# A router on one core: logits in four column strips, row transposes moved into the shared blocks

## The chip, the cores and the metric

The kernel runs on one core of one Trainium2 chip, as one launch. The metric is the device time of the program in microseconds (us), taken as the median of several runs.

## The reference

Two layers work on `x` of 8 x 256 x 512 in float32: a GRU feeding a causal attention, and a second attention feeding a mixture of experts. All but the last is untouched here. What the last computes, cut to what matters:

```python
# x: 2048 tokens x 512; E = 16 experts of inner size 352, top 4; two shared experts
logits = x @ gate_w.T                                   # 2048 x 16
grouped = logits.reshape(T, N_GROUP, E // N_GROUP)      # 4 groups of 4
_, group_idx = jax.lax.top_k(grouped.max(axis=-1), TOPK_GROUP)
...
logits = jnp.where(keep[..., None], grouped, 0.0).reshape(T, E)
topk_w, topk_ids = jax.lax.top_k(jax.nn.softmax(logits, axis=-1), TOP_K)
combine = jnp.zeros((T, E), x.dtype).at[rows, topk_ids].add(topk_w * SCALE)
...
out = sum over experts e of combine[:, e] * (silu_and_mul(x @ w_gate_up[e]) @ w_down[e])
out = out + silu_and_mul(x @ shared_gate_up) @ shared_down
```

The router's matrix product is in float32; the experts' products run as three products of a split into two reduced-precision parts.

## The kernel before

The program runs in stages: GRU, first attention, second attention, and then `share_and_route` and `routed_experts`, each a block in which every engine has its own instruction list, ordered by semaphores. The change lies in `share_and_route`.

It starts with the second attention's output in on-chip memory as `seqT`: 128 partitions hold 512 features in four pieces of 128 (index `k`), for 2048 tokens in the free dimension (view `xT`). Tokens count as 16 row tiles of 128 (`TILES`), and as 8 blocks of 256 (`NB`, `TILE`) for the two shared experts.

- **Logits (L2079).** TensorE multiplies, for each row tile `i` and piece `k`, the tokens as stationary operand (128 x 128) by the gate matrix `gw` as the moving one (16 columns), into `ps_m`, so tokens lie on partitions. In the trace each float32 product is two records. VectorE copies the result at L2038 and ranks the four groups (`route_groups`, L1931 to L1942).
- **Row turns (L2087).** The routed stage gathers tokens by rows from `x_rows` in device memory, so the 16 row tiles are transposed by TensorE, four 128 x 128 transposes each, into two alternating PSUM banks `ps_x`, copied by ScalarE into two alternating buffers `rows_sb` (L1882), and stored by a transfer that SP issues (L1791). Turn `i` waits for the copy of row `i - 2`, and the copy of row `i` waits for the store of row `i - 2`.
- **Blocks (`block_of`).** For each block, six chunks `c` (two shared experts of three chunks of the inner dimension) of `gate_up` (L1647) go into three PSUM banks `ps_gu`; ScalarE takes silu of a chunk (L1873), VectorE multiplies (L1917), ScalarE casts the first part (L1875), VectorE forms the rest (L1919); then six `down` products (L1658), and VectorE adds into `x1` (L1926). The splits of the next block's input are `x_hi` (ScalarE) and `x_lo` (VectorE, L1909).
- **Routing between chunks.** VectorE's list interleaves the chunks of blocks 0 to 2 with the softmax, the ranking of experts (`route_rank`, four times five operations of 1.2 us), the slots (`route_slots`) and the lists; TensorE counts positions after block 1. GpSimd then writes the slot list with 64 indirect transfers, and SP loads it back for the gathers.
- **SP's order.** `gw`; the first shared expert's weights (two halves, L1632); zero fills of `x_rows` and `sums` (L1782) and the empty slot list; then a wait for the first expert; the second expert's two halves; the 16 row stores, each waiting for its copy; the stores of the sums per block; later the loads of the routed experts.

TensorE's list is thus strictly: all logits, all 16 row turns, block 0 to 7. ScalarE's is: `x_hi(0)`, all 16 row copies, the chunks. TensorE waits for the first expert's weights ahead of chunk 0 of block 0 and for the second's ahead of chunk 3.

Of the kernel before, what the change touches and what calls it, by code (L numbers as in the profile page):

```python
# [17 lines left out]
P = 128  # L18
B, T, D = 8, 256, 512
N = B * T  # L20
KC = D // P
HD = 16
PAD = 32
# [14 lines left out]
E, TOPK, GROUPS, TOPG, RSCALE = 16, 4, 4, 2, 16.0  # L38
# [7 lines left out]
TILES = N // P  # L46
# [16 lines left out]
def wait(engine, sem, count):  # L63

    if not (isinstance(count, int) and count <= 0):
        engine.wait_ge(sem, count)  # L66
# [1569 lines left out]
def split_products(hi, lo, x_hi, x_lo):  # L1636

    return ((hi, x_hi), (hi, x_lo), (lo, x_hi))


def gate_up(pe, into, m, w, x_hi, x_lo):

    r0, rows = ICH[m]
    for half, off in enumerate((r0, I + r0)):
        for k in range(KC):
            for n, (a, b) in enumerate(split_products(w.gu_hi, w.gu_lo, x_hi, x_lo)):
                mm = pe.matmul(into[0:rows, half * TILE:(half + 1) * TILE], a[:, k, off:off + rows], b[:, k, :],  # L1647
                               start=(k == 0 and n == 0), stop=(k == KC - 1 and n == 2))
    return mm
# [60 lines left out]
def share_and_route(nc, seqT, x1, gate_wT, w_split, x_rows, sums, slot_list, s):  # L1710
# [3 lines left out]
    C = SHARED * NCH  # L1714
    POOL_SETUP = 15
    PEELED = 3
    MAXTILES = N // RTILE
    SLOTS = E // RING
    with ExitStack() as ctx:  # L1719
        def sb(name, shape, dt=F32):  # L1720
            return ctx.enter_context(nc.sbuf_tensor(name, shape, dt))

        def sem(name):
            return ctx.enter_context(nc.semaphore("h_" + name))

        xT = seqT[:, :].rearrange("p (k n) -> p k n", k=KC)
        gw = sb("gw", [P, KC, E])
        used = [0]

        def room(*shape):  # L1730
            size = int(np.prod(shape))
            part = s.stage[:, used[0]:used[0] + size]
            used[0] += size
            names = "abc"[:len(shape)]
            return part.rearrange(f"p ({' '.join(names)}) -> p {' '.join(names)}", **dict(zip(names[1:], shape[1:])))\
                if len(shape) > 1 else part

        rows_sb, zeros = [room(D) for _ in range(2)], room(D)
# [5 lines left out]
        e_eq = s.stage[:, used[0]:used[0] + 4 * E * E].rearrange("p (i a b) -> p i a b", i=4, a=E)  # L1744
        used[0] += 4 * E * E
        logits, before = room(TILES, E), room(E, E)
        begun = s.stage[0:1, begun_at:begun_at + NT * E].rearrange("p (t e) -> p t e", e=E)
        beyond = s.stage[0:1, begun_at:begun_at + NT * SLOTS].rearrange("p (t j) -> p t j", j=SLOTS)
        some, order, begin, have, which = (sb(n, [1, E]) for n in ("some", "order", "begin", "have", "which"))
# [5 lines left out]
        counts, tiles_of, start = (sb(n, [P, E]) for n in ("counts", "tiles_of", "start"))  # L1755
        full, limit = sb("full", [P, E, MAXTILES]), sb("limit", [P, MAXTILES])
        tile_no, limit_slot = sb("tile_no", [1, NT]), sb("limit_slot", [1, SLOTS])
# [7 lines left out]
        s_gw, s_id, s_lg, s_rows, s_rows_out = (sem(n) for n in ("gw", "id", "lg", "rows", "rows_out"))  # L1765
        s_rows_st = [sem("rows_st0"), sem("rows_st1")]
# [93 lines left out]
        @block.scalar  # L1860
        def _(act):
            def x_hi(b):

                wait(act, s_gu, C * b)
                nc.scalar.copy(s.x_hi[:], xT[:, :, bass.ds(b * TILE, TILE)]).then_inc(s_xhi, 1)

            def chunk(b, c):
                n, m = C * b + c, c % NCH
                act.wait_ge(s_gu, n + 1)

                wait(act, s_hlo, n - 2)
                rows = ICH[m][1]
                nc.scalar.activation(s.act_g[0:rows, m, :], s.ps_gu[m][0:rows, 0:TILE], ACT.Silu).then_inc(s_silu, 1)  # L1873
                act.wait_ge(s_hid, n + 1)
                nc.scalar.copy(s.hid_hi[0:rows, c, :], s.act_g[0:rows, m, :]).then_inc(s_hhi, 1)  # L1875

            x_hi(0)

            for i in range(TILES):
                act.wait_ge(s_rows, i + 1)  # L1880
                wait(act, s_rows_st[i % 2], 16 * (i // 2))
                nc.scalar.copy(rows_sb[i % 2][:], s.ps_x[i % 2][:]).then_inc(s_rows_out, 1)  # L1882
            for b in range(PEELED):
                for c in range(C):
                    chunk(b, c)
                    if b == 0 and c == NCH:
                        act.wait_ge(s_ex, 1)
                        nc.scalar.activation(ex[:], ex[:], ACT.Exp).then_inc(s_ex, 1)
                x_hi(b + 1)
            with act.Fori(PEELED, NB - 1) as b:  # L1890
                for c in range(C):
                    chunk(b, c)
                x_hi(b + 1)
            for c in range(C):
                chunk(NB - 1, c)

        @block.vector
        def _(dve):
            done = [0]

            def then(ins):

                done[0] += 1
                ins.then_inc(s_route, 1)
                dve.wait_ge(s_route, done[0])
# [128 lines left out]

            x_lo(0)
            dve.wait_ge(s_id, POOL_SETUP)
            dve.wait_ge(s_lg, 1)
            then(nc.vector.tensor_copy(logits[:], s.ps_m[:, 0:TILES * E].rearrange("p (i e) -> p i e", e=E)))  # L2038
            route_groups()
            for c in range(C):  # L2040
                chunk(0, c)
# [22 lines left out]
            accumulate(2)  # L2064
            with dve.Fori(PEELED, NB - 1) as b:
                for c in range(C):
# [7 lines left out]
        @block.tensor  # L2074
        def _(pe):
            pe.wait_ge(s_gw, 16)
            for i in range(TILES):
                for k in range(KC):
                    mm = pe.matmul(s.ps_m[:, i * E:(i + 1) * E], xT[:, k, i * P:(i + 1) * P], gw[:, k, :],  # L2079
                                   start=(k == 0), stop=(k == KC - 1))  # L2080
            mm.then_inc(s_lg, 1)

            pe.wait_ge(s_id, POOL_SETUP)
            for i in range(TILES):
                wait(pe, s_rows_out, i - 1)
                for c in range(KC):
                    mm = pe.transpose(s.ps_x[i % 2][:, c * P:(c + 1) * P], xT[:, c, i * P:(i + 1) * P], s.ident[:])  # L2087
                mm.then_inc(s_rows, 1)

            def block_of(b):  # L2090
                pe.wait_ge(s_xlo, b + 1)
                for c in range(C):
                    h, m = divmod(c, NCH)
                    if isinstance(b, int) and b == 0 and m == 0:
                        pe.wait_ge(s.s_ld, 16 * EXPERT_LOADS * (h + 1))

                    wait(pe, s_hid, C * b + (c - 2))
                    gate_up(pe, s.ps_gu[m], m, s.w[h], s.x_hi, s.x_lo).then_inc(s_gu, 1)
                for c in range(C):
                    h, m = divmod(c, NCH)  # L2100
                    pe.wait_ge(s_hlo, C * b + (c + 1))
                    for j in range(SUB):
                        if c == 0:

                            wait(pe, s_acc, SUB * b + (j - 1))
                        mm = down(pe, s.ps_y[j], m, j, s.w[h], s.hid_hi[:, c, :], s.hid_lo[:, c, :], c == 0, c == C - 1)
                        if c == C - 1:
                            mm.then_inc(s_y, 1)
                    if isinstance(b, int) and b == NB - 1 and c == NCH - 1:
                        mm.then_inc(s_free, 1)  # L2110

            def positions():

                pe.wait_ge(s_chosen, 1)
                pos, counted = s.ps_m[:, 0:TILES * E], s.ps_m[:, TILES * E:TILES * E + E]
                pe.matmul(pos, earlier[:], chosen[:].rearrange("p i e -> p (i e)"), start=True, stop=True,
                          skip_group_check=True)
                for i in range(TILES - 1):
                    later = TILES - 1 - i
                    pe.matmul(s.ps_m[:, (i + 1) * E:TILES * E].rearrange("p (i e) -> p i e", e=E), ones[:],  # L2120
                              chosen[:, i, None, :].broadcast_to((P, later, E)), start=False, stop=True,
                              skip_group_check=True)
                for i in range(TILES):
                    mm = pe.matmul(counted, ones[:], chosen[:, i, :], start=(i == 0), stop=(i == TILES - 1),
                                   skip_group_check=True)
                mm.then_inc(s_pos, 1)

            block_of(0)
            block_of(1)
            positions()  # L2130
            block_of(2)
            with pe.Fori(PEELED, NB - 1) as b:
                block_of(b)
            block_of(NB - 1)
# [298 lines left out]
```

## Time and profile before

| | |
|---|---|
| median of 3 runs | 2972.92 us (2970.41 to 2973.86) |
| profiled execution | 2976.54 us, span 2974.8 us |
| TensorE busy in that span | 2694.2 us (91%), mean granted clock 0.813 |
| VectorE, ScalarE, GpSimd busy | 1584.1, 1146.5, 929.7 us |
| `share_and_route` in the span | about 2077 to 2369 us |
| `routed_experts` | about 2369 us to the end |

Times in the rows count from the start of the profiled span. PE is TensorE's products, PEld its weight loads, DVE is VectorE, ACT ScalarE, POOL GpSimd, SP the engine that issues most transfers. A clock of 1.00 is 2.4 GHz, 0.50 is 1.2 GHz.

### The profile page before, as it was taken

What the parts mean: (1) busy time and instruction counts of PE and PEld (TensorE: products, weight loads), DVE (VectorE), ACT (ScalarE), POOL (GpSimd) and SP (SyncE); (2) the same over time, 40 slices, a digit from 0 to 9 for tenths busy, and PEclk for the clock granted to TensorE, in tenths of its full rate; (3) what the DMA queues carried; (4) which work ended last, traced back from release to release, by engine and by line L of the source; (5) the groups of instructions that cost most, each with busy time, mean ns of one, the idle gap of its engine ahead of it and who ended that gap; (6) DMA issues with size and microseconds to landing.
All of it is one profiled execution on the core that took longest, in us unless ns stands there. A gap on an engine that the chain in (4) does not pass through costs nothing. (4 is left out here: it accounts for less than half of the span.)

```text
span 2974.8 us, 102408 instructions
## 1 busy us (share of the span) xinstructions
PE 2694.2 (91%) x37928; PEld 2053.2 (69%) x37929; DVE 1584.1 (53%) x6674; ACT 1146.5 (39%) x3371; POOL 929.7 (31%) x2015
## 2 busy tenths in 40 slices
PE   6999999999999789989749999998889899999875
PEld 3489999999999766666513333332879799999875
DVE  4367777777777554445366766674272233333322
ACT  3244444444444344444315666666212111111110
POOL 0044444444444432332231221210007133334322
PEclk9955555555555699999969999999789899999987
DMA  3133434333333322222143443340400356566786
GB/s 142 43 136 135 144 134 151 135 143 143 135 143 135 108 77 72 65 58 75 34 89 64 83 86 75 69 81 18 177 15 22 140 145 142 140 190 141 230 306 163
DMA packets 114993, 341.02 MB, mean 115 GB/s; under 512 B 22177, under 2 KB 52641, under 8 KB 107121
## 3 DMA queue, kind: packets, MB, share of 16 engines
q1 hardware_dynamic: 94064, 291.60, 30.7%
q0 software_dynamic: 19744, 41.50, 7.5%
q10 hardware_dynamic: 1056, 6.29, 0.5%
q8 instruction: 71, 1.16, 0.2%
q14 instruction: 58, 0.47, 0.1%
HBM read 207.50 MB, written 135.23 MB: 115 GB/s over the span
## 5 line engine op out<-in xcount | busy, mean ns | idle before, releaser
L1478 DVE TENSOR_REDUCE neg_max<-c_s 128x1 f32<-128x512 f32 x512 | 317.5, 682 | 131.1 <-PE c_s L1546 130.2
L1422 ACT ACTIVATE w_stage<-c_t 128x512 f32<-128x512 f32 x512 | 281.2, 597 | 163.0 <-PE c_t L1555 158.2
L506 PE MATMUL ps_n<-h,w_hi 128*128 128x16 f16 x4096 | 331.6, 174 | 0.7 <-issue 0.7
L502 PE MATMUL ps_r<-h,w_lo 128*128 128x8 f16 x4096 | 332.0, 169 | 0.0
L502 PE MATMUL ps_n<-h,w_lo 128*128 128x8 f16 x4096 | 326.8, 168 | 0.0
L506 PE MATMUL ps_z<-h,w_hi 128*128 128x16 f16 x4096 | 317.9, 174 | 0.0
L506 PE MATMUL ps_r<-h,w_hi 128*128 128x16 f16 x4096 | 314.3, 174 | 0.0
L502 PE MATMUL ps_z<-h,w_lo 128*128 128x8 f16 x4096 | 313.1, 168 | 0.0
L502 PEld LDWEIGHTS ps_r<-h,w_lo 128*128 128x128 f16 x4096 | 262.8, 105 | 2.6
L506 PEld LDWEIGHTS ps_n<-h,w_hi 128*128 128x128 f16 x4096 | 262.7, 104 | 0.7 <-issue 0.7
L502 PEld LDWEIGHTS ps_n<-h,w_lo 128*128 128x128 f16 x4096 | 262.8, 104 | 0.0
L506 PEld LDWEIGHTS ps_r<-h,w_hi 128*128 128x128 f16 x4096 | 262.7, 104 | 0.0
L269 POOL COPY seqT<-h 128x16 f32 (+1 forms) x512 | 118.3, 231 | 458.8 <-DVE h L437 458.8
L2314 PE MATMUL e_gu<-ring,x_hi 128*128 x952 | 256.0, 331 | 3.6 <-issue 1.8
L506 PEld LDWEIGHTS ps_z<-h,w_hi 128*128 128x128 f16 x4096 | 256.6, 104 | 0.0
L502 PEld LDWEIGHTS ps_z<-h,w_lo 128*128 128x128 f16 x4096 | 256.6, 104 | 0.0
L2206 POOL DMA_INDIRECT sums<-seqT,slots x79 | 125.1, 1583 | 363.1 <-DMA sums<-seqT,slots 248.1
L330 ACT ACTIVATE r<-r_sum 128x16 f32<-128x16 f32 x512 | 110.4, 216 | 329.4 <-DVE r_sum L408 329.4
L1546 PE MATMUL c_s<-k_st,q_st 99*128 99x512 bf16 x512 | 202.4, 398 | 35.8 <-DMA k_st<-key_bias 23.0
L277 POOL TENSOR_TENSOR wi_hi<-wi_hi,wi_lo 128x306 fp32r<-128x306 f32 x256 | 213.8, 835 | 1.1
L1555 PE MATMUL c_t<-q_st,k_st 102*128 102x512 bf16 x512 | 196.4, 386 | 16.7 <-ACT w_stage L1422 6.8
L2227 ACT ACTIVATE act_g<-e_gu 128x352 f32<-128x352 f32 x79 | 36.7, 464 | 432.5 <-PE e_gu L2314 432.5
(311 smaller groups left out, 6924.9 us busy)
## 6 DMA issues: line engine op xcount, KB each, us to landing
ring<-w_split SPq DMA_DIRECT2D x36, 2176.0 KB, 12.1
wi_hi<-w_all SPq DMA_DIRECT2D x64, 612.0 KB, 3.8
w_split<-wi_lo SPq DMA_DIRECT2D x64, 612.0 KB, 3.1
w_split<-wi_hi SPq DMA_DIRECT2D x64, 612.0 KB, 3.3
q_st<-q_parts SPq DMA_DIRECT2D x128, 128.0 KB, 2.9
q_parts<-parts SPq DMA_DIRECT2D x32, 192.0 KB, 2.7
q_st<-q_parts SPq DMA_DIRECT2D x32, 192.0 KB, 3.1
q_parts<-parts SPq DMA_DIRECT2D x16, 384.0 KB, 2.6
```

Of the source, the lines that this page charges most:

```text
L269: pool.tensor_copy(state(t, a), h32[a][:])
L277: pool.tensor_tensor(e_raw[q][:, cols].bitcast(F32R), e_raw[q][:, cols], e_hi[q][:, cols], ALU.subtract)\
L330: nc.scalar.activation(to[a][:], of[a][:], ACT.Sigmoid, scale=1 / WSCALE).then_inc(done[a], 1)
L502: pe.matmul(gate_view(g, c // HC)[:, c % HC, 0, :], w_lo[:, k, cols(g, c)], h16[:, k, 0, :], start=False, stop=False, skip_group_check=True)
L506: return pe.matmul(gate_view(g, c // HC)[:, c % HC, :, :], w_hi[:, k, cols(g, c)], h16[:, k, :, :], start=False, stop=last, skip_group_che ...
L1422: nc.scalar.activation(probs[4 * (k % 2) + i][:], ps_t[i % 2][:], ACT.Exp).then_inc(s_exp, 1)
L1478: nc.vector.tensor_reduce(neg_max[l % 2][:, i:i + 1], ps_s[RING[i]][:], AX_X, ALU.max, negate=True)\
L1546: pe.matmul(ps_s[RING[i]][:], q_st[q][0:MROW, h, a * P:(a + 1) * P], k_st[q][0:MROW, h, :], start=True, stop=True).then_inc(s_s, 1)
L1555: pe.matmul(ps_t[i % 2][:], k_st[q][:, h, k * P:(k + 1) * P], q_st[q][:, h, :], start=True, stop=True).then_inc(s_t, 1)
L2206: pool.indirect_dma_start(sums, bass.IndirectOffsetOnAxis(ap=s.slots[:, t, 0:1], axis=0), y_sb[t % 2], None, compute_op=ALU.add).then_inc( ...
L2227: nc.scalar.activation(act[q][:, 0:I], ps_g[q][:, 0:I], ACT.Silu).then_inc(s_silu, 1)
L2314: mm = pe.matmul(into[:, 0:I], a, b, start=(k == 0 and n == 0), stop=(k == KC - 1 and n == 2))
```

## The change

The gate matrix, padded on the host from 16 to 32 columns (`PAD`), becomes the stationary operand. The four quarters of the tokens (512 each, `j`) are the moving ones, and each goes into a strip of 32 partitions of one PSUM bank, `ps_gu[0]`; `k` is the outer loop. The logits then lie with experts on partitions. ScalarE copies them to `gateT`, TensorE turns them in four 128 x 128 transposes into `ps_m`, and VectorE copies them from there. Of the row turns, six (`FIRST`) stay ahead of the blocks; the turned logits come between the first and the second. The other ten go into blocks 0 and 1: TensorE turns one row after each of the first ten `gate_up` chunks, and ScalarE copies it between that chunk's silu and its cast.

```diff
     PEELED = 3
+    FIRST = 6
...
-        gw = sb("gw", [P, KC, E])
+        gw = sb("gw", [P, KC, PAD])
...
+        gateT = sb("gateT", [P, 512])
...
+            def rows_out(i):
+                act.wait_ge(s_rows, i + 1)
+                wait(act, s_rows_st[i % 2], 16 * (i // 2))
+                nc.scalar.copy(rows_sb[i % 2][:], s.ps_x[i % 2][:]).then_inc(s_rows_out, 1)
+
             def chunk(b, c):
...
                 nc.scalar.activation(s.act_g[0:rows, m, :], s.ps_gu[m][0:rows, 0:TILE], ACT.Silu).then_inc(s_silu, 1)
+                if isinstance(b, int) and FIRST + n < TILES:
+                    rows_out(FIRST + n)
                 act.wait_ge(s_hid, n + 1)
                 nc.scalar.copy(s.hid_hi[0:rows, c, :], s.act_g[0:rows, m, :]).then_inc(s_hhi, 1)
 
             x_hi(0)
-
-            for i in range(TILES):
-                act.wait_ge(s_rows, i + 1)
-                wait(act, s_rows_st[i % 2], 16 * (i // 2))
-                nc.scalar.copy(rows_sb[i % 2][:], s.ps_x[i % 2][:]).then_inc(s_rows_out, 1)
+            act.wait_ge(s_lg, 1)
+            nc.scalar.copy(gateT[:], s.ps_gu[0][:]).then_inc(s_gw, 1)
+            for i in range(FIRST):
+                rows_out(i)
...
-            dve.wait_ge(s_lg, 1)
-            then(nc.vector.tensor_copy(logits[:], s.ps_m[:, 0:TILES * E].rearrange("p (i e) -> p i e", e=E)))
+            dve.wait_ge(s_lg, 2)
+            turned = s.ps_m[:].rearrange("p (c j e) -> p j c e", c=4, j=4)[:, :, :, 0:E]
+            then(nc.vector.tensor_copy(logits[:].rearrange("p (j c) e -> p j c e", j=4), turned))
...
-            for i in range(TILES):
-                for k in range(KC):
-                    mm = pe.matmul(s.ps_m[:, i * E:(i + 1) * E], xT[:, k, i * P:(i + 1) * P], gw[:, k, :],
-                                   start=(k == 0), stop=(k == KC - 1))
+            for k in range(KC):
+                for j in range(4):
+                    mm = pe.matmul(s.ps_gu[0][PAD * j:PAD * j + PAD, :], gw[:, k, :], xT[:, k, 512 * j:512 * (j + 1)],
+                                   start=(k == 0), stop=(k == KC - 1), skip_group_check=True)
             mm.then_inc(s_lg, 1)
-
             pe.wait_ge(s_id, POOL_SETUP)
-            for i in range(TILES):
+
+            def turn_rows(i):
                 wait(pe, s_rows_out, i - 1)
                 for c in range(KC):
                     mm = pe.transpose(s.ps_x[i % 2][:, c * P:(c + 1) * P], xT[:, c, i * P:(i + 1) * P], s.ident[:])
                 mm.then_inc(s_rows, 1)
+
+            for i in range(FIRST):
+                if i == 1:
+                    pe.wait_ge(s_gw, 17)
+                    for c in range(4):
+                        mm = pe.transpose(s.ps_m[:, c * P:(c + 1) * P], gateT[:, c * P:(c + 1) * P], s.ident[:])
+                    mm.then_inc(s_lg, 1)
+                turn_rows(i)
...
                     gate_up(pe, s.ps_gu[m], m, s.w[h], s.x_hi, s.x_lo).then_inc(s_gu, 1)
+                    if isinstance(b, int) and FIRST + C * b + c < TILES:
+                        turn_rows(FIRST + C * b + c)
...
-        "gate_wT": a["L0_ffn_gate_w"].T,
+        "gate_wT": np.pad(a["L0_ffn_gate_w"].T, ((0, 0), (0, PAD - E))),
```

## Rows read from the trace of the kernel before

**Rows 1.** The page: TensorE's busy time, and the chain that ended last, by engine.
```profile
PE 2694.2 (91%) x37928; PEld 2053.2 (69%) x37929; DVE 1584.1 (53%) x6674; ACT 1146.5 (39%) x3371; POOL 929.7 (31%) x2015
...
DMA 16%; issue 3%; POOLq 0%; POOL 0%
```
**Rows 2.** Busy time by stretch: length; PE, PEld, DVE, ACT, POOL; clock, DMA share, GB/s.
```profile
2081.00:2108.60 27.60, 27.59 (x130) 27.59 (x131) 0.00 (x0) 0.00 (x0) 0.00 (x1) 0.50 0.88 345
2108.60:2129.00 20.40, 15.43 (x69) 11.83 (x68) 3.58 (x9) 8.79 (x15) 0.00 (x0) 0.58 0.48 180
2129.00:2150.00 21.00, 21.00 (x161) 20.21 (x161) 11.63 (x18) 9.09 (x16) 0.00 (x0) 1.00 0.07 26
...
2380.00:2500.00 120.00, 120.00 (x718) 111.99 (x718) 43.94 (x72) 24.31 (x54) 43.69 (x34) 1.00 0.56 138
```
**Rows 3.** Timeline from the logits to block 0: start, length, engine, line.
```profile
2081.01 27.49 PE L2079 MATMUL e_m<-gw,seqT 128*128 128x16 f32 x128 [4.85 <-DMA gw<-gate_wT]
...
2108.34 3.74 PE L2087 MATMUL e_x<-ident_e,seqT 128*128 128x128 f32 x16
...
2112.19 0.59 ACT L1882 COPY w_stage<-e_x 128x512 f32<-128x512 f32 x1 [1.28 <-DMA x_rows<-w_stage]
...
2112.83 0.66 PE L2087 MATMUL e_x<-ident_e,seqT 128*128 128x128 f32 x4 [0.75 <-ACT w_stage L1882]
...
2127.93 0.56 PE L1647 MATMUL e_gu<-x_hi,ring 128*128 128x256 f32 x1
```
**Rows 4.** Timeline of SP's transfers: the zero fill, the second expert.
```profile
2081.03 0.38 SPq L1782 DMA_DIRECT2D x_rows<-w_stage  x1
...
2092.35 0.83 SPq L1632 DMA_DIRECT2D ring<-w_split  x2
```
**Rows 5.** Transfers issued 2076 to 2132, two about 2092: count, KB each, median us to landing.
```profile
x_rows<-w_stage SPq DMA_DIRECT2D x16, 256.0 KB, 2.0
x_rows<-w_stage SPq DMA_DIRECT2D x1, 512.0 KB, 12.6
...
ring<-w_split SPq DMA_DIRECT2D x1, 2176.0 KB, 8.7
...
ring<-w_split SPq DMA_DIRECT2D x2, 2176.0 KB, 11.5
```
**Rows 6.** Busy time by microsecond, the end of the second expert's load.
```profile
2105.00:2106.00 1.00, 1.00 (x7) 1.00 (x6) 0.00 (x0) 0.00 (x0) 0.00 (x0) 0.50 0.04 17
```
**Rows 7.** Timeline of the second attention's end: products in four strips.
```profile
2072.87 1.92 PE L1565 MATMUL c_o<-w_stage,v_st 128*32 128x512 f32 x16
```
**Rows 8.** Timeline of weight loads: four turns at half clock, then at full.
```profile
2375.64 0.94 PEld L2295 LDWEIGHTS e_x<-ident_e,seqT 128*128 128x128 f32 x4
...
2481.95 0.47 PEld L2295 LDWEIGHTS e_x<-ident_e,seqT 128*128 128x128 f32 x4
2482.39 0.19 PEld L2314 LDWEIGHTS e_gu<-ring,x_hi 128*128 128x128 f32 x1
```
**Rows 9.** Timeline of TensorE: two rows of blocks 1 and 2 with idle time.
```profile
2164.36 0.58 PE L1647 MATMUL e_gu<-x_hi,ring 128*128 128x256 f32 x1 [4.50 <-DVE x_lo L1909]
...
2213.84 0.58 PE L1647 MATMUL e_gu<-x_hi,ring 128*128 128x256 f32 x1 [8.36 <-DVE act_g L1917]
```
**Rows 10.** Timeline of VectorE: the product of block 0's chunk 3.
```profile
2140.53 0.42 DVE L1917 TENSOR_TENSOR act_g<-act_g,e_gu 128x256 f32<-128x256 f32 x1 [1.55 <-ACT act_g L1873]
```
**Rows 11.** Busy time by two microseconds, clock third from last.
```profile
2112.00:2114.00 2.00, 1.06 (x8) 0.75 (x8) 0.43 (x2) 1.17 (x2) 0.00 (x0) 1.00 0.43 162
...
2168.00:2170.00 2.00, 2.00 (x11) 2.00 (x11) 0.00 (x0) 0.11 (x1) 0.00 (x0) 0.50 0.03 9
2170.00:2172.00 2.00, 2.00 (x19) 2.00 (x18) 1.23 (x3) 0.68 (x2) 0.00 (x0) 1.00 0.00 0
```
**Rows 12.** Waits from 2127 to 2372: total, times, longest.
```profile
POOL seqT L1706 <- POOLq L1719: 48.4, 1, 48.4
```

## The prediction, made before the run

> **What bounds the kernel now.** I read the page first: TensorE is busy for 91% of the span, and the chain that ended last is the scatter-add transfers of the routed part, preceded by nothing that names the router [rows 1]. That chain tells only how the last 600 us end; it can't say what a router 300 us earlier is worth. So the second view is the busy time by stretch [rows 2]. From 2081.0 to 2108.6 TensorE is full, at a granted clock of 0.50 (1.2 GHz), and VectorE and ScalarE do nothing: these are the logits. From 2108.6 to 2129.0 TensorE is busy for 15.4 of 20.4 us and nobody computes much: these are the row turns. Then come the shared blocks at 1.00, and the routed stage runs TensorE 120.00 of 120.00 us at 1.00. The third view, the timeline [rows 3], gives the edges: logits 2081.01 for 27.49 us, turns from 2108.34, first product of block 0 at 2127.93. The turns go at the pace of a ring of two buffers: ScalarE's third copy waits 1.28 us for a store, and TensorE waits 0.75 us for that copy. So 47 us lie between the previous stage and block 0, all on TensorE's program order. After block 0, TensorE's idle rows [rows 9] end by VectorE; later blocks and tiles are dense. GpSimd's list work has cover: its next gather waits 48.40 us for the stage to end [rows 12]. So what block 0 to 2 end earlier, the kernel ends earlier.
>
> **The logits.** Removed: 128 instructions, 27.49 us [rows 3]. Added: 16 products of 512 columns in four strips, one record pair each. The attention has that very form: 16 records (two sets of four strips) take 1.92 us, so a set takes some 0.9 at full clock [rows 7]. Four sets take 3.7 us, and 7.4 at half clock, which is what this stretch has. Behind it a 0.59 us copy on ScalarE [rows 3] and four turns of the logits (0.44 to 0.94 us, below). So the turned logits stand by about 2091, and VectorE's group ranking (before: from 2108.6) is done long before block 0. The doubled gate matrix is 64 KB instead of 32; at 17 us of cover (next part) its landing costs nothing.
>
> **What is late next.** TensorE then wants the first six rows. Rows 0 to 3 turn at once, since rows 0 and 1 are copied and rows 2 and 3 fill the two banks. Row 2's copy waits for row 0's store. That store is queued on SP, which first waits until 2092.35 for the first shared expert and then issues the second expert's two loads of 2176 KB [rows 4]. Both stores stand behind those loads on SP's queue. Does a transfer pass a load ahead of it there? The zero fill says no: issued at 2081.03, behind the first expert's loads, 512 KB took 12.6 us, until 2093.6, just after those loads were through at 2092.35; alone, a 256 KB store takes 2.0 us [rows 4, 5]. The second expert's first half lands after 8.7 us and the mean of both is 11.5, so the second half takes 14.3 us [rows 5]: issued some 0.4 us after 2092.35, it lands at about 2107.1. Traffic is nearly gone after 2105.0 [rows 6], so the last two us are a straggler.
>
> Row 0's store lands some 0.6 us later, 2107.7 (512 KB behind the first load took 1.3), row 1's at 2108.3. Copy of row 2 until 2108.4, row 4 turned from then (TensorE resumes 0.64 us after such a copy starts [rows 3]), at half clock 0.94 us; row 5 behind it; block 0 starts at about 2110.0. Before it was 2127.9: 17.9 us. Bounds: without the straggler 20; if each store takes its lone 2.0 us after the load, 16.4. On ScalarE, copies 4 and 5 and then the first silu are queued behind this wait; the two copies end by about 2112, before block 0's first chunk is out. Chunk 3's own wait for the second expert is over by then. SP's later stores of the sums queue behind row 15's; only the stage's end waits for them.
>
> **Ten turns inside blocks 0 and 1.** Price: in the routed stage four turns stand between dense products; weight loads begin at 2481.95 for the turns and at 2482.39 for the next product: 0.44 us a row at full clock. At half clock the four take 0.94 [rows 8].
> Block 0: VectorE ends it. Its product of chunk 3 starts at 2140.53 [rows 10], and from there ranking and products fill VectorE until block 1's input at 2164.36, for which TensorE waits 4.50 us [rows 9]. Before chunk 3's products are out, rows 6, 7 and 8 have been turned: 1.3 us, 1.8 with one of them at half clock; I take 1.5. Rows 9 to 11 fall into the wait. If that cover were gone they would cost 1.3.
> Block 1: after 2164.36 TensorE's next idle row ends only at 2213.84 [rows 9], and what ends that one (VectorE's slots) begins behind block 2's first chunk. So its four turns count in full: 1.8.
> ScalarE's copy between silu and the cast costs between nothing (the product on VectorE covers it) and its 0.59 us, once, on chunk 3: I take 0.2, nearer nothing, since the copy starts while VectorE multiplies.
>
> **The clock.** TensorE now idles from about 2092 to 2108, then works densely. After its wait in block 0 it ran from 2164.36 until about 2170 at half clock (0.50 in 2168 to 2170, 1.00 in 2170 to 2172); after the turns' dense start at 2108.34 it had 1.00 from 2112 on [rows 3, 9, 11]. So 3.7 to 5.6 us of half clock from 2108.4, of which block 0 has 2.1 to 4.0 and loses half, 1.05 to 2.0. Before, block 0 ran from 2127.93 and had 1.00 from 2129 [rows 2, 3], a loss of 0.55. Net 0.5 to 1.45; I take 1.0.
> The run of turns alone from 2108.34 was followed by 1.00 [rows 3, 11]. The Trainium skill (TensorE: Matmul & The Clock Gate, Part 4: PE-mode transpose) says the full clock does not engage for transposes; by that, block 0 would pay the whole 5.6 us, lose 2.8, net 2.25 instead of 1.0, and the sum would be 12.1 instead of 13.4. The trace disagrees at 2112, so the measured rise stands.
>
> **Sum.** 17.9 - 1.5 - 1.8 - 0.2 - 1.0 = 13.4 us. The profiled execution took 2976.54 us, 1.7 more than its span, and 3.6 more than the median 2972.92. So 2963.1 for a run like it, and 2959.5 at the median, -0.45%. With all bounds at their ends: 20 less 0.5 and with turns free, 19.5; 16.4 less ten turns at 0.94, 0.59 and 1.45, 5.0.
>
> **Rivals.**
> *The stores pass the load.* If they share the engines with it, rows 0 and 1 are out by 2097 and block 0 begins there. Its chunk 3 then waits for the second expert, pushed by six rows (1.5 MB) from 2107.1 to about 2110.6. Before, chunk 3 began some 9.2 us into block 0, and its product on VectorE 3.4 later; so that product would come at 2114.0 to 2115.5 instead of 2140.53. Less 0.2 and 1.8, some 24 us: 2949. Against it stands the zero fill [rows 5].
> *The strips do not overlap.* Sixteen products one after the other take 4 x 7.4, nearly 30 us. Then logits end near 2110, the row stores go at the old pace, block 0 starts near 2116: 12 - 4.5 leaves 7.5, 2965. Against it: 16 such records in 1.92 us [rows 7].
> *Slower: the turns hold the clock down.* If interleaved turns kept TensorE at 0.50 through blocks 0 and 1, four chunks of block 0 (2.9 us each) and the 24 us of block 1 that ran at full clock would double: +11 and +24, with seven turns at 0.94, 6.6. Against 17.9 that leaves 24 us lost: 2997. It decides from about 11 us of doubled work. The sentence of the Trainium skill cited above (TensorE: Matmul & The Clock Gate, Part 4: PE-mode transpose) points this way. Against it: routed tiles hold such turns every few us and the stretch has 1.00 [rows 2, 8].
> *The gain is given back.* A later wait may absorb it: the only candidates are GpSimd's lists, with 48.40 us to spare [rows 12], and VectorE's slots, which move with block 2. No change: 2972.
>
> **How the numbers follow.** Forecast 0.78, stores pass 0.09, strips serial 0.03, slower 0.05, given back 0.05. About 0.2%, 6 us, is what a measurement can tell from no change. Forecast, passing stores and serial strips are faster, but the forecast's lower end (5.0) isn't, 0.02: faster 0.88, same 0.07, slower 0.05. The forecast's own range is 2954 to 2965. The whole range takes in the passing stores and ends at 2966, leaving the slower cases out: 2949 to 2966.
>
> **What would show it.** Logits of 4 to 8 us; TensorE idle for some 16 us before row 4, released by ScalarE, which waits for a store of x_rows; block 0 from about 2110; ten groups of four turns between chunks, 0.44 us each; VectorE's product of chunk 3 near 2125; the stage's end 13 us earlier, and the routed stage as long as before. I would be wrong if row 0's store landed well before 2105, if the clock stayed at 0.50 beyond block 0's first chunk, or if TensorE waited in block 1 for ScalarE's casts.

## The result

The changed kernel takes 2958.99 us (2955.08 to 2963.72), the kernel before 2972.49 in the same comparison: ratio 0.9956, 95% interval 0.9946 to 0.9966, so 13.5 us faster and between 10 and 16.

The two profiled executions differ by 20.6 us of span. Not all of it is the change. Two rows of each timeline bound the stage: SP's issue of the gate matrix, and the first load that SP issues from its list of the routed stage. Before:

```profile
2077.39 0.40 SPq L1777 DMA_DIRECT2D gw<-gate_wT  x1
...
2370.29 0.82 SPq L1632 DMA_DIRECT2D ring<-w_split  x2
```

After:

```profile
2075.32 0.40 SPq L1779 DMA_DIRECT2D gw<-gate_wT  x1
...
2353.03 0.82 SPq L1632 DMA_DIRECT2D ring<-w_split  x2
```

The stage lasts 292.90 us before and 277.71 after: 15.2 us. Of the rest of the 20.6, 2.1 lie ahead of it and 3.3 behind it, where both kernels run the same instructions. So I compare stages by this measure, and give places in them as us after the gate matrix's issue ("+32.0").

The timeline after, from the logits to block 0:

```profile
2078.73 5.60 PE L2088 MATMUL e_gu<-seqT,gw 128*32 128x512 f32 x32 [4.63 <-DMA gw<-gate_wT]
...
2084.40 0.59 ACT L1888 COPY gateT<-e_gu 128x512 f32<-128x512 f32 x1 [8.02 <-PE e_gu L2088]
...
2085.04 0.66 PE L2103 MATMUL e_m<-ident_e,gateT 128*128 128x128 f32 x4
...
2086.81 0.66 PE L2096 MATMUL e_x<-ident_e,seqT 128*128 128x128 f32 x4 [0.24 <-ACT w_stage L1872]
...
2105.09 1.22 ACT L1872 COPY w_stage<-e_x 128x512 f32<-128x512 f32 x2 [18.34 <-DMA x_rows<-w_stage]
...
2105.73 1.97 PE L2096 MATMUL e_x<-ident_e,seqT 128*128 128x128 f32 x8 [18.26 <-ACT w_stage L1872]
2107.35 0.56 PE L1647 MATMUL e_gu<-x_hi,ring 128*128 128x256 f32 x1
```

To be compared with [rows 3]. The logits fell from 27.49 to 5.60 us, but TensorE then stands for 18.26 us, because ScalarE's copy of row 2 waits 18.34 us for a store. Block 0 starts at +32.0 instead of +50.5. What holds the store is in the list of transfers, those issued at 2091.0 to 2091.3 (KB each, us to landing):

```profile
ring<-w_split SPq DMA_DIRECT2D x1, 2176.0 KB, 13.6
x_rows<-w_stage SPq DMA_DIRECT2D x1, 256.0 KB, 13.8
```

Row 0's store was issued right behind the second half of the second expert and lands right behind it, after 13.8 us where the stores behind the loads took 2.0 in the kernel before [rows 5]. It had also been kept back before that: its copy ended at +10.2, but SP's list waited for the first expert, so the store was issued at +15.9.

Inside the blocks, VectorE's product of chunk 3 and its split for block 1, and TensorE's first product of block 1 (compare [rows 9, 10]):

```profile
2121.95 0.42 DVE L1925 TENSOR_TENSOR act_g<-act_g,e_gu 128x256 f32<-128x256 f32 x1 [1.93 <-ACT act_g L1880]
...
2144.56 1.23 DVE L1917 TENSOR_TENSOR x_lo<-seqT,x_hi 128x1024 fp32r<-128x1024 f32 x1
```
```profile
2145.84 0.58 PE L1647 MATMUL e_gu<-x_hi,ring 128*128 128x256 f32 x1 [5.78 <-DVE x_lo L1917]
```

And the clock, two microseconds a row (third number from the end; compare [rows 11]):

```profile
2104.00:2106.00 2.00, 0.27 (x1) 0.27 (x2) 0.00 (x0) 0.86 (x2) 0.00 (x0) 0.50 0.38 145
2106.00:2108.00 2.00, 2.00 (x11) 2.00 (x11) 0.00 (x0) 0.51 (x2) 0.00 (x0) 0.50 0.70 262
2108.00:2110.00 2.00, 2.00 (x11) 2.00 (x11) 0.00 (x0) 1.90 (x3) 0.00 (x0) 0.50 0.38 141
2110.00:2112.00 2.00, 2.00 (x19) 2.00 (x18) 0.00 (x0) 0.66 (x2) 0.00 (x0) 0.99 0.32 121
```

### The profile page after: what moved, and what is told of

It reads as the page before. It is cut to its first block and busy times, and to the rows that moved or that the text cites. A ratio compares the mean times of both kernels' runs of the same rounds, so it can differ in the third digit from the quotient of the medians.

```text
span 2954.2 us, 102225 instructions
## 1 busy us (share of the span) xinstructions
PE 2659.1 (90%) x37836; PEld 2023.4 (68%) x37837; DVE 1587.6 (54%) x6674; ACT 1146.2 (39%) x3372; POOL 929.0 (31%) x2015
## 3 DMA queue, kind: packets, MB, share of 16 engines
q1 hardware_dynamic: 94064, 291.63, 30.8%
## 5 line engine op out<-in xcount | busy, mean ns | idle before, releaser
L1422 ACT ACTIVATE w_stage<-c_t 128x512 f32<-128x512 f32 x512 | 281.2, 597 | 163.1 <-PE c_t L1555 158.5
L1546 PE MATMUL c_s<-k_st,q_st 99*128 99x512 bf16 x512 | 202.4, 398 | 35.8 <-DMA k_st<-key_bias 22.9
```

The source lines that it names most:

```text
L1422: nc.scalar.activation(probs[4 * (k % 2) + i][:], ps_t[i % 2][:], ACT.Exp).then_inc(s_exp, 1)
L1546: pe.matmul(ps_s[RING[i]][:], q_st[q][0:MROW, h, a * P:(a + 1) * P], k_st[q][0:MROW, h, :], start=True, stop=True).then_inc(s_s, 1)
```

## The experiments

All places are read from the timelines, in us after the gate matrix's issue: TensorE's first product of block 0, VectorE's product of chunk 3, its splits `x_lo` for blocks 1 and 2, the end of the stage. The interval is that of the ratio to the kernel before as it ran in the same comparison; its medians there were 2970.80 to 2973.19.

| kernel | median us | interval | block 0 | chunk 3 | x_lo 1 | x_lo 2 | stage |
|---|---|---|---|---|---|---|---|
| before | 2972.49 | | 50.5 | 63.1 | 85.7 | 109.2 | 292.9 |
| changed | 2958.99 | 0.9946 to 0.9966 | 32.0 | 46.6 | 69.2 | 94.2 | 277.7 |
| e1 strips only | 2968.82 | 0.9982 to 1.0004 | 46.6 | 59.4 | 82.0 | 105.6 | 289.2 |
| e2 moves only | 2960.55 | 0.9940 to 0.9968 | 34.8 | 49.2 | 71.8 | 96.6 | 280.2 |
| e3 stores on ScalarE's queue | 2953.36 | 0.9918 to 0.9962 | 19.6 | 39.8 | 62.4 | 87.4 | 271.1 |
| e4b no late turns | 2956.04 | 0.9920 to 0.9953 | 33.9 | 47.9 | 70.4 | 93.3 | 277.0 |
| e5 busy wait | 2956.11 | 0.9922 to 0.9955 | 34.8 | 49.8 | 72.4 | 97.6 | 281.2 |
| e5b busy wait, longer | 2959.27 | 0.9936 to 0.9969 | 34.0 | 47.4 | 70.0 | 94.6 | 278.1 |
| e6 early loads | 2955.93 | 0.9927 to 0.9961 | 31.5 | 46.2 | 68.8 | 93.8 | 277.6 |
| e7 late rows | 2946.81 | 0.9897 to 0.9942 | 15.2 | 35.6 | 58.2 | 84.0 | 268.4 |
| e8 late rows, early loads | 2940.42 | 0.9876 to 0.9915 | 13.7 | 28.4 | 52.5 | 77.8 | 261.8 |
| e9 as e8, old logits | 2957.30 | 0.9931 to 0.9964 | 32.1 | 45.4 | 68.0 | 92.5 | 276.6 |

Theory: the gain is the time at which block 0 can start, and in the changed kernel that is set by the row stores behind the second expert's load, not by the logits. Rivals: the removed logits themselves are the gain; the late turns are free, or cost all ten.

**e1, the strips alone.**
```diff
-    FIRST = 6
+    FIRST = TILES
```


> Only the logits part of the change: strips and turned logits, but all sixteen row turns stay ahead of block 0. Theory (the second shared expert's load holds the row stores back on SP's queue, and the ring of two buffers paces the turns): row 2's copy still waits until some 29.8 us after the gate matrix's issue, as in the changed kernel, then the turns go on at the old pace and block 0 starts 15.7 us later, some 45.5 us after that issue (50.5 before, 32.0 changed). The stage is then about 5 us shorter than before, the time about 2967. Rival (the 22 us taken out of the logits are the gain): block 0 some 29 us after the issue, the time about 2951 to 2957.

ScalarE's first two waits for a store in its timeline:
```profile
2114.12 1.22 ACT L1872 COPY w_stage<-e_x 128x512 f32<-128x512 f32 x2 [20.06 <-DMA x_rows<-w_stage]
2116.82 1.26 ACT L1872 COPY w_stage<-e_x 128x512 f32<-128x512 f32 x2 [1.48 <-DMA x_rows<-w_stage]
```
As the theory had it: row 2's copy at +30.8, block 0 at +46.6. Twenty-two us of TensorE work are gone and the stage is 3.7 us shorter; the interval of the time includes no change.

**e2, the moves alone.**
```diff
-            for k in range(KC):
-                for j in range(4):
-                    mm = pe.matmul(s.ps_gu[0][PAD * j:PAD * j + PAD, :], gw[:, k, :], xT[:, k, 512 * j:512 * (j + 1)],
...
+            for i in range(TILES):
+                for k in range(KC):
+                    mm = pe.matmul(s.ps_m[:, i * E:(i + 1) * E], xT[:, k, i * P:(i + 1) * P], gw[:, k, :],
...
```


> Only the moves: the logits as before (27.5 us), six row turns ahead of block 0 and ten in blocks 0 and 1. Theory: the logits end some 31.1 us after the gate matrix's issue, the second expert's load is through by then, six turns take about 9 us, block 0 starts at about 40 (50.5 before, 32.0 changed); less 3.4 us for the turns inside the blocks the stage is about 7 us shorter than before, the time about 2965.5. So neither part alone gives the 13.5 us, and the two parts add up to about it. Rival (the moves alone make the gain, since the logits were hidden behind the loads anyway): as fast as the changed kernel, 2959.

TensorE's timeline:
```profile
2084.48 26.85 PE L2085 MATMUL e_m<-gw,seqT 128*128 128x16 f32 x128 [3.27 <-DMA gw<-gate_wT]
...
2111.17 3.74 PE L2093 MATMUL e_x<-ident_e,seqT 128*128 128x128 f32 x16
2115.65 1.97 PE L2093 MATMUL e_x<-ident_e,seqT 128*128 128x128 f32 x8 [0.74 <-ACT w_stage L1872]
2117.27 0.56 PE L1647 MATMUL e_gu<-x_hi,ring 128*128 128x256 f32 x1
```
My number, +40, was wrong in two terms. The six turns took 6.1 us, not 9, since only one wait of 0.74 us falls among them. And the logits ended at +28.9, not +31.1, mostly as the gate matrix landed early and they began at +2.1 instead of +3.6 (over all runs 2.0 to 4.0); I take that for chance of this execution. Block 0 starts at +34.8, 2.8 us after the changed kernel's, and the stage is 12.7 us shorter than before, some 10.5 without these 2.2 us (an estimate). So most of the gain is the moved turns; the strips add 2.5 us in the profile, by the same estimate up to 5, which the times (2960.6 against 2959.0) do not resolve.

**e3, the stores on another queue.**
```diff
+            def rows_store(i):
+                act.wait_ge(s_rows_out, i + 1)
+                act.dma_start(x_rows[i * P:(i + 1) * P, :], rows_sb[i % 2][:]).then_inc(s_rows_st[i % 2], 16)
...
+                if isinstance(b, int) and FIRST + n < TILES:
+                    rows_store(FIRST + n)
...
             for i in range(FIRST):
                 rows_out(i)
+                rows_store(i)
...
-            for i in range(TILES):
-                sp.wait_ge(s_rows_out, i + 1)
-                sp.dma_start(x_rows[i * P:(i + 1) * P, :], rows_sb[i % 2][:]).then_inc(s_rows_st[i % 2], 16)
```


> The changed kernel with the sixteen row stores issued by ScalarE on its own queue, not by SP behind the second expert's load. Theory (position in SP's queue is what delays row 0's store): row 2's copy waits for some 2 to 4 us instead of 18.3; block 0 starts when the first expert has landed, 15 to 19 us after the gate matrix's issue instead of 32.0; chunk 3 then waits for the second expert, pushed by the row stores to some 31.5 us; VectorE's product of chunk 3 comes at about 35 instead of 46.6, the stage is about 11 us shorter than the changed kernel's 277.7, the time about 2948. Rival (the sixteen transfer engines are full, so the store is late on any queue): row 2's copy still waits some 18 us, the time 2959.

Row 0's store and two of ScalarE's copies in its timeline, and the landing of its stores, those issued at 2079 to 2090, at 2090 to 2095 and at 2101 to 2110:
```profile
2083.20 0.36 ACTq L1873 DMA_DIRECT2D x_rows<-w_stage  x1
...
2089.89 0.58 ACT L1869 COPY w_stage<-e_x 128x512 f32<-128x512 f32 x1 [5.50 <-DMA x_rows<-w_stage]
...
2100.68 0.58 ACT L1869 COPY w_stage<-e_x 128x512 f32<-128x512 f32 x1 [8.34 <-DMA x_rows<-w_stage]
```
```profile
x_rows<-w_stage ACTq DMA_DIRECT2D x2, 256.0 KB, 6.9
...
x_rows<-w_stage ACTq DMA_DIRECT2D x2, 256.0 KB, 11.1
...
x_rows<-w_stage ACTq DMA_DIRECT2D x4, 256.0 KB, 2.0
```
The place in SP's list is a cause: row 0's store is issued at +9.6 instead of +15.9, ahead of the second expert, the wait falls from 18.3 to 5.5 us, and block 0 starts at +19.6. But for a store that meets the loads the rival holds nearly in full: on a queue of its own it took 6.9 us beside the first expert's load and 11.1 beside the second's, against 13.8 behind that load on SP's queue. So by estimate the order within a queue is worth some 3 us of the 13.8, and the load beside the store the rest. The Trainium skill (DMA: Bandwidth & Descriptors, Issuing engines are not separate DMA queues) says that transfers issued from different engines share the same 16 DMA engines; the 11.1 agrees. The second wait of 8.34 us holds row 4's copy, and behind it on ScalarE block 0's first silu; so chunk 3 comes at +39.8, not at +35, and the profile's stage gains 6.6 us of the 11 expected. The four times, 2946 to 2961, leave the size of the gain open: the interval overlaps the changed kernel's.

**e4b, no late turns.**
```diff
-                sp.wait_ge(s_rows_out, i + 1)
+                sp.wait_ge(s_rows_out, min(i + 1, FIRST))
...
-                if isinstance(b, int) and FIRST + n < TILES:
-                    rows_out(FIRST + n)
...
-                    if isinstance(b, int) and FIRST + C * b + c < TILES:
-                        turn_rows(FIRST + C * b + c)
```


> The changed kernel without the ten late row turns and copies; SP stores the last two copied rows in their place, so ten of the sixteen row tiles hold other tokens' rows. Theory (three turns of block 0 and four of block 1 lie on the path, 0.44 us each, and a copy of 0.2): block 0's third split of the input comes 1.5 to 2.0 us earlier against block 0's start and the stage is 3.3 us shorter, some 274.4, the time about 2956. Rival 1 (VectorE covers all): the stage stays at 277.7. Rival 2 (all ten turns and ScalarE's copies count): 4.4 to 10 us shorter.

VectorE's products of chunks 0 and 3, and its splits for blocks 1 and 2:
```profile
2118.37 0.42 DVE L1923 TENSOR_TENSOR act_g<-act_g,e_gu 128x256 f32<-128x256 f32 x1 [25.66 <-ACT act_g L1880]
...
2126.85 0.42 DVE L1923 TENSOR_TENSOR act_g<-act_g,e_gu 128x256 f32<-128x256 f32 x1 [1.55 <-ACT act_g L1880]
```
```profile
2149.40 1.22 DVE L1915 TENSOR_TENSOR x_lo<-seqT,x_hi 128x1024 fp32r<-128x1024 f32 x1
2172.31 1.23 DVE L1915 TENSOR_TENSOR x_lo<-seqT,x_hi 128x1024 fp32r<-128x1024 f32 x1 [0.53 <-ACT x_hi L1867]
```
The load landed later in this run (row 2's copy at +31.7, 29.8 in the changed kernel), so block 0 and with it the whole stage say nothing here; the distances do. From chunk 0's product to chunk 3's: 8.5 us, 9.8 with the turns (1.3, three turns of 0.43). From chunk 3's product to the split: 22.6 in both; the turns there are free. From the first split to the second: 22.9, 24.9 with the turns. That is 2.0, of which the clock takes a part: block 1 began with 5.2 us at half clock in the changed kernel and with 4.0 here, which by estimate is worth half of the difference, 0.6, and leaves 1.4 for its four turns. Both rivals fall: neither none nor all ten count.

**e5 and e5b, TensorE kept busy in the wait.**
```diff
             for i in range(FIRST):
+                if i == 4:
+                    for n in range(80):
+                        pe.matmul(s.ps_y[0][PAD * (n % 4):PAD * (n % 4) + PAD, :], gw[:, n // 4 % KC, :], xT[:, n // 4 % KC, 512 * (n % 4):512 * (n % 4 + 1)],
+                                  start=True, stop=True, skip_group_check=True)
```


> The changed kernel with 80 extra strip products (their result is not used) on TensorE between row 3 and row 4, some 17 us at full clock in the 18.3 us for which it waits. Theory (the idle stretch costs block 0 its clock): granted clock 1.00 at block 0's first product instead of 0.50, the first chunk's product on VectorE 3.5 us after block 0's start instead of 4.83, block 0 itself some 0.5 us earlier, the stage 1.9 us shorter than 277.7, about 275.8; the time about 2957, which a time alone hardly tells from 2959. Rival (the clock falls or rises whatever was run before): 4.8 us again, 277.7.

> As the run with 80 extra strip products, but with 92 of them (19.9 us), since in that run the wait was 21.1 us, 3.7 us of it without work, and the clock fell again in these. Theory: with less than a microsecond idle ahead of row 4, rows 4 and 5 and block 0's first chunk run at a granted clock of 1.00, and VectorE's first product comes 3.5 to 3.7 us after block 0's start instead of 4.83; where the load lands early, block 0 starts up to 2 us late instead. Rival (the clock falls at this place for another reason): 4.8 us or more again.

TensorE's timeline of e5, then the clock of e5b over the same place:
```profile
2085.75 17.37 PE L2107 MATMUL e_y<-seqT,gw 128*32 128x512 f32 x160
2106.82 1.97 PE L2096 MATMUL e_x<-ident_e,seqT 128*128 128x128 f32 x8 [3.70 <-ACT w_stage L1872]
```
```profile
2114.00:2116.00 2.00, 1.40 (x13) 0.96 (x10) 0.00 (x0) 1.17 (x2) 0.00 (x0) 1.00 0.20 78
2116.00:2118.00 2.00, 2.00 (x20) 2.00 (x19) 0.00 (x0) 0.74 (x2) 0.00 (x0) 1.00 0.55 198
```
In e5 the load came late and left 3.70 us of idle; the granted clock was 0.50 again from 2106 to 2112, so e5 settles nothing. In e5b with 92 products 0.60 us of idle time is left and the clock stays at 1.00. From block 0's start to chunk 3's product it takes 13.4 us, 14.6 in the changed kernel: the wait costs 1.2 us of clock. The first product alone came at 4.4, not at 3.5 to 3.7, as ScalarE's copies of rows 4 and 5 and its table load stood ahead of the silu. The time shows none of this.

**e6, early loads.**
```diff
             load_expert(sp, w_split, E, s.ring, 0, s.s_ld)
+            load_expert(sp, w_split, E + 1, s.ring, 2 * WCOLS, s_slots)
...
-            sp.wait_ge(s.s_ld, 16 * EXPERT_LOADS)
-            load_expert(sp, w_split, E + 1, s.ring, 2 * WCOLS, s.s_ld)
```


> The changed kernel with the second expert's load issued directly behind the first's, ahead of the zero fills, without the wait for the first. Theory (row 0's store lands when all that is ahead of it on SP's queue is through, so only the sum of bytes counts and the gap that SP's wait left): the loads are through 3 to 4 us earlier, then the zero fills, row 2's copy waits some 15 us instead of 18.3, block 0 starts at about 29 us after the gate matrix's issue instead of 32.0, the stage about 274.5, the time about 2956. Rival (each store needs its own slot behind the load that SP last waited for): no change, 32.0.

Block 0 at +31.5, 0.5 us earlier, not 3, and the stage 277.6, not 274.5; that the time, 2955.9, meets the 2956 is chance. There was hardly a gap to close: in the changed kernel the zero fills ran into SP's wait, and the DMA engines' share stood at 0.93 or more from 2078 to 2102, but for 0.76 in the two us from 2088. The row stores still stand behind the same bytes. Only the size was wrong; the stores still wait for all that is ahead.

**e7 and e8, late rows.** Two rows ahead of block 0, the other fourteen after chunks 3 to 16; e8 has e6's loads too.
```diff
-    FIRST = 6
+    FIRST = 2
+    HELD = NCH
...
-                if isinstance(b, int) and FIRST + n < TILES:
-                    rows_out(FIRST + n)
+                if isinstance(b, int) and HELD <= n and FIRST + n - HELD < TILES:
+                    rows_out(FIRST + n - HELD)
...
-                    if isinstance(b, int) and FIRST + C * b + c < TILES:
-                        turn_rows(FIRST + C * b + c)
+                    if isinstance(b, int) and HELD <= C * b + c and FIRST + C * b + c - HELD < TILES:
+                        turn_rows(FIRST + C * b + c - HELD)
```


> Only two rows turned ahead of block 0 and the other fourteen from chunk 3 on, but the second expert's load where the changed kernel has it (after the wait for the first, behind the zero fills). Theory (the held row copies, not the load order, are what the changed kernel loses; the early loads alone gave 0.5 us): block 0 starts when the first expert has landed, some 15 us after the gate matrix's issue; chunk 3 waits for the second until 29 to 32, its product on VectorE comes at 33 to 36 instead of 46.6; the stage is 10 to 13 us shorter than 277.7, the time about 2947. Rival (late rows alone suffice, since the load is through in time): as fast as with the early loads, 2940.

> The early loads of the kernel above, and only two rows turned ahead of block 0; the other fourteen follow from chunk 3 of block 0 on (chunks 3 to 16), so no copy waits for a store behind a load. Theory (the loads themselves are the next bound): block 0 starts when the first expert has landed, 15 to 16 us after the gate matrix's issue, chunk 3 waits for the second until 23 to 25, VectorE's product of chunk 3 comes at 27 to 28.5 instead of 46.6; block 1 holds six turns instead of four, block 2 five, some 1.5 us more; stage about 260, time about 2941, faster than the changed kernel by 18 us. Rival (VectorE's routing or ScalarE sets the pace of block 0 whenever it starts): less than 5 us gained.

TensorE's two waits for weights, in e7 and then in e8, and e7's clock behind the second one:
```profile
2092.26 0.55 PE L1647 MATMUL e_gu<-x_hi,ring 128*128 128x256 f32 x1 [5.06 <-DMA ring<-w_split]
...
2107.51 0.38 PE L1647 MATMUL e_gu<-x_hi,ring 128*128 128x256 f32 x1 [3.90 <-DMA ring<-w_split]
```
```profile
2087.30 0.35 PE L1647 MATMUL e_gu<-x_hi,ring 128*128 128x256 f32 x1 [3.45 <-DMA ring<-w_split]
...
2098.48 0.39 PE L1647 MATMUL e_gu<-x_hi,ring 128*128 128x256 f32 x1 [0.90 <-DMA ring<-w_split]
```
```profile
2106.00:2108.00 2.00, 0.49 (x4) 0.49 (x5) 0.00 (x0) 0.00 (x0) 0.00 (x0) 1.00 0.31 113
2108.00:2110.00 2.00, 2.00 (x13) 2.00 (x12) 0.00 (x0) 0.00 (x0) 0.00 (x0) 0.58 0.01 5
2110.00:2112.00 2.00, 2.00 (x13) 2.00 (x12) 0.00 (x0) 0.00 (x0) 0.00 (x0) 0.57 0.00 0
```
Both times came as expected (2947 and 2941; 2946.8 and 2940.4), and so did chunk 3 (+35.6 and +28.4); e7's stage is 9.3 us shorter than the changed kernel's, not 10 to 13. With no row copy held ahead of it, block 0 starts at +15.2, as soon as the first expert is there; the early loads, worth 0.1 us of the stage in e6, are worth 6.6 here, since now the second expert is what chunk 3 waits for. Of chunk 3's 7.2 us between the two, 5.7 are the end of that wait (+30.5 and +24.8); the other 1.5 come behind it, where e7 runs chunk 3 mostly at half clock and e8 at full. e8 beats the changed kernel: its interval lies wholly below.

**e9, e8 with the old logits** (the edit of e2 on e8).

> The kernel above with the old logits (128 records, 27.5 us) in place of the strips. Theory (the strips are worth little in the changed kernel only because a load ends at the same time; with the loads out of the way they set block 0's start): block 0 starts some 33 us after the gate matrix's issue instead of 15 to 16, the stage about 13 us longer than with strips, some 273, the time about 2954. Rival (the logits never were on the path): as fast as the kernel above.

Block 0 at +32.1 again, the stage 14.8 us longer than e8's, the time 2957.3 against 2940.4. The 14.8 is somewhat over the 13 expected. The strips that were worth 2.5 to 5 us in the changed kernel are worth 15 here.

## Why the prediction came out, step by step

- *Row 0's store waits behind the second expert.* Shown by the 13.8 us landing, and by e3 and e7, which take the store off that place or take the need for it away. That a queue of its own would let it pass the load is not shown: beside the second expert e3's stores still took 11.1 us. The straggler was there in the landing; it differs from run to run (row 2's copy from +29.3 to +32.5 over the changed kernel, e4b, e5 and e6).
- *Block 0 starts 17.9 us earlier.* 18.5.
- *The logits take 3.7 to 7.4 us.* 5.60; the clock rose within them. Covered, as said: by e2 the 22 us saved in them are worth 2.5 to 5.
- *Turns in block 0: 1.5.* 1.3, 0.43 us each; rows 9 to 11 free. *In block 1: 1.8.* 1.4 from split to split, about 0.35 each.
- *ScalarE's copy: 0.2.* 0.06: from chunk 3's product to the split it is 22.61 us after and 22.55 before.
- *The clock: 1.0 net.* 0.7 (first product 4.83 us after block 0's start, 4.13 before). Against a full clock e5b puts it at 1.2, and the old kernel paid about half a us itself. The clock was full 4.3 us after the dense start with row 4's turns at 2105.73, within the 3.7 to 5.6 taken.
- *Sum.* 18.5 - 1.3 - 1.4 - 0.1 - 0.7 = 15.0 against a stage shorter by 15.2 and a forecast of 13.4. Each cost was set some tenths too high and the gain 0.6 too low; the medians differ by 13.5, within an interval of 10 to 16. So the mechanism is shown, but that 13.5 stands 0.1 from the forecast is luck.
- *The rivals.* The strips overlap. The turns do not hold the clock down: it stays at 1.00 from 2112 until block 0's last wait. The Trainium skill's sentence on transposes (TensorE: Matmul & The Clock Gate, Part 4) would have had block 0 pay 5.6 us at half clock; it paid 2.7, and nothing between its chunks. GpSimd's lists kept their cover: their wait at the end is 48.5 us, 48.4 before [rows 12].

One reading of the prediction did not hold. It turned the Trainium skill's sentence down by the clock of 1.00 "from 2112 on" in the turns of the kernel before. That held for under 4 us; the other turns ran at half clock, as the 0.58 of [rows 2] says, and so did all six rows of e2. The kernel before, then e2:
```profile
2114.00:2116.00 2.00, 0.80 (x6) 0.56 (x4) 0.00 (x0) 0.84 (x2) 0.00 (x0) 0.85 0.52 192
2116.00:2118.00 2.00, 1.50 (x8) 0.96 (x6) 0.00 (x0) 0.75 (x2) 0.00 (x0) 0.50 0.70 262
```
```profile
2112.00:2114.00 2.00, 2.00 (x11) 1.64 (x10) 1.86 (x5) 1.17 (x2) 0.00 (x0) 0.50 0.13 49
2114.00:2116.00 2.00, 1.25 (x7) 0.85 (x6) 1.20 (x4) 0.72 (x2) 0.00 (x0) 0.50 0.58 213
```
Shown is that turns between dense products left the clock at 1.00; whether a run of turns alone raises it stays open.

What I did not see: I priced the two parts as one and would have split them wrongly. My figure for the moves alone was 7 us; they are 12.7, some 10.5 by the estimate under e2.

## What to carry to other kernels

Ask what ends at the same time as the work you remove: 22 us less on TensorE were worth 2.5 to 5 here and 15 once a load had been taken out of the way. Where a ring of two buffers waits for a small store, issuing it behind a large load cost nearly that load's whole length here, and another queue beside the load saved little; do the work that needs the store later, rather than ahead of the load's end. And compare a stage from its own first to its own last row: the spans differed by 5 us outside the stage, where no edit lies.

## What the runs showed of the hardware

Four strips of 128 x 32 by 512 columns in float32 take 0.87 us a set at full clock (e5's 160 records, two to a product, in 17.37 us). Four 128 x 128 float32 turns between dense products cost 0.43 us. A 256 KB store took 2.0 us with no load about, 6.9 and 11.1 beside such loads on another queue (medians of two), and 13.8 behind one on the same queue. In e5 TensorE's clock was at half again behind 3.70 us without work; in e7 the work behind 3.90 us began at full clock, which fell to half within the first us of it.
